# Hot-tap convolution issued product by product, three PSUM banks for the products, early attention inside the last products, last sample tiles ahead of the cross scores, 18 filler matmuls

## The chip, the cores and the metric

The kernel runs on all 8 cores of one Trainium2 chip. Four images are computed, two cores to an image; each core computes everything of its image up to the last block and then its own half of the positions. The metric is the device time in microseconds of the slowest core. TensorE is called PE, VectorE DVE, ScalarE ACT, GpSimd POOL and SyncE SP, as in the profile.

## What is computed

Four blocks run one after the other on x of 4 x 128 x 32 x 32 (128 channels, 1024 positions):

```python
x = L0(x)   # attention with 32 reduced channels, projected back, + x
x = L1(x)   # 1x1 conv to 32 channels, deformable 3x3 conv, 1x1 conv back, + x, relu
x = L2(x)   # attention with 16 query/key channels, gamma * out + x
x = L3(x)   # group norm, attention with 128 channels, projection, (x + h) / sqrt(2)
# the deformable conv of L1, and the attention of L2:
off = conv3x3(h, woff) + boff                    # 9 taps: y, x and a mask each
samp = bilinear(h, y, x) * sigmoid(mask)         # 4 corners a tap and position
out = einsum('bckhw,ock->bohw', samp, w2) + b2
attn = softmax(einsum('bnq,bqm->bnm', q, k))     # 1024 x 1024
out = einsum('bcm,bnm->bcn', v, attn)
```

## The kernel before

The work is written out by hand: every engine has one program (a `@block` function) in which small functions of the same name stand in a fixed order, and semaphores tie them together. An engine works its list strictly in that order, so a function that waits holds up all that stands behind it. The positions are cut into 8 tiles of 128 and two halves of 512.

**The deformable convolution.** Of the 9 taps, 5 are gathered by DMA: `got` gets 8 tiles x 5 taps, 40 indirect DMAs from POOL (L461), in groups of four, each group waiting until the one before has landed. DVE weighs and adds the corners (`l1_samples`, L1607 to L1615), PE turns the tile (`l1_turn`, L712), ACT copies it, PE multiplies by w2 (`l1_conv2`, L719). The other 4 taps, the hot ones, are done on PE: for each tap and half (8 products, numbered 0 to 7) DVE writes one-hot columns (`l1_hot`, L1559, 8 chunks), PE multiplies the table by them (`l1_gather`, L669, 24 matmuls of 512 columns, three for each chunk), PE spreads the corner weights over the rows (`l1_spread`, L690), ACT copies the spread, DVE multiplies both (`l1_product`, L1601), and PE folds the product into the convolution (`l1_conv2_hot`, L701), four products at a time. Product 0 lies in PSUM bank b1, the others take turns in c0 and c1. The result goes through `l1_conv2` on ACT, `l1_conv3` on PE (L734), `l1_end` on DVE and ACT, in three groups: tiles 0 to 3, 4 and 5, 6 and 7.

**The attention of L2.** Tiles 0 to 3 are ready first, and their attention among themselves is the early part: `l2_project(0)` (L750, L754), `l2_scores` (L767) with the maxima on DVE (L1637), `l2_shift_early` (L525), whose rows ACT copies into q2 so that the exponent needs no subtraction, `l2_shifted_early` (L780) with its exponentials on ACT, and `l2_values_early` (L789). The cross part is the scores of tiles 4 to 7 against the rest (`l2_cross_keys` L803, `l2_cross_queries` L813), of which only the maxima are kept. After `l2_shift(1)` and `l2_shift(0)` (L525 again, on all rows) the shifted scores and values run without further dependence on L1. `keep_warm(bank, count)` (L480) issues matmuls of the identity by itself whose result nobody reads.

What sets the order around the change is thus the list of each engine, the PSUM banks (a0 a1 b0 b1 c0 c1 d0 d1, of 512 columns) and the landing of the gathers.

## Time and profile before

| | us |
|---|---|
| median of 3 runs | 193.87 (193.25 to 195.49) |
| the profiled execution | 192.12 |
| its span, slowest core (core 3) | 190.3 |
| spans of the 8 cores | 184.2 to 190.3 |
| PE busy, core 3 | 168.5 (89%) |
| DVE, ACT, POOL busy | 104.4, 78.4, 49.2 |

The span runs from the first to the last instruction of a core; the device time has 1.8 us more around it. Busy time of an engine is summed over its instructions; a busy PE may be a PE at its lower clock, which the granted clock tells (1.0 is 2.4 GHz, 0.5 is 1.2 GHz, a figure between is a mean over time at both).

### The profile page before, as it was taken

The page shows a single profiled execution, that of the slowest core. Times are in us where ns is not written, and L with a number is a line of the kernel's source. Part 1 is how long each engine was busy: PE and PEld are TensorE (multiplying, and loading weights), DVE is VectorE, ACT ScalarE, POOL GpSimd, SP SyncE. Part 2 cuts the span into 40 slices and gives each one's busy share as a digit, 9 for nine tenths or more (in the row PEclk, how much of TensorE's full clock was granted, in tenths as well). Part 3 has the DMA queues.
Part 4 walks back from the last instruction along what each step waited for, and adds up shares of the span by engine and source line. Part 5 has one row for each costly group of instructions (what it writes and reads, how often), then busy time and mean ns, then how long its engine had stood idle before and what let it go on. Part 6 is the DMA issues. An engine that isn't in the chain of part 4 may idle for free.

```text
span 190.3 us, 2905 instructions; the slowest of 8 cores (184.2 to 190.3 us)
## 1 busy us (share of the span) xinstructions
PE 168.5 (89%) x1096; PEld 104.1 (55%) x1096; DVE 104.4 (55%) x249; ACT 78.4 (41%) x158; POOL 49.2 (26%) x58
## 2 busy tenths in 40 slices
PE   6799999988999789999988619969789999799994
PEld 1375542875544234444434305956555997378993
DVE  0679850367986699747117820364482027766531
ACT  2665475366422210110116116342406576466550
POOL 3013000002655573485566550000600003000000
PEclk9999999999999969999999985596679999999999
DMA  4260000002111110111111110000000000000001
GB/s 106 70 242 0 3 0 0 0 7 55 45 41 38 45 41 27 47 35 34 45 41 41 40 45 3 0 0 0 0 0 3 0 0 0 5 0 0 0 3 55
DMA packets 2640, 5.32 MB, mean 28 GB/s; under 512 B 834, under 2 KB 1474, under 8 KB 2498
## 3 DMA queue, kind: packets, MB, share of 16 engines
q0 software_dynamic: 1280, 2.62, 4.6%
q1 hardware_dynamic: 1058, 1.99, 3.4%
q10 hardware_dynamic: 288, 0.52, 0.8%
q8 instruction: 9, 0.15, 0.3%
q14 instruction: 5, 0.04, 0.1%
HBM read 4.61 MB, written 0.52 MB: 27 GB/s over the span
## 4 chain that ended last, share of the span: by engine, by line
PE 72%; DMA 6%; ACT 6%; DVE 6%; another core or an unknown queue 4%; issue 3%; DVEq 1%; ACTq 0%; SPq 0%
PE pc L669 18%; PE pd L934 4%; DMA wts<-weights_dram 3%; DMA x<-x_dram 3%; PE pq L652 3%; PE pq L547 3%; PE pc L561 2%; PE pd L561 2%; PE pq L921 2%; PE pq L841 2%; PE pa L841 2%; PE pq L734 2%; PE pq L719 2%; ACT cells L1185 2%
## 5 line engine op out<-in xcount | busy, mean ns | idle before, releaser
L461 POOL DMA_INDIRECT got<-cell_table,rows_all x40 | 40.3, 1008 | 56.0 <-DMA cell_table<-tabS 30.5
L669 PE MATMUL pc<-hots,table 128*128 128x512 bf16 x168 | 39.4, 387 | 1.9 <-DVE product L1601 1.9
L669 PEld LDWEIGHTS pc<-hots,table 128*128 128x128 bf16 x168 | 16.4, 100 | 20.7 <-DVE product L1601 2.2
L1559 DVE TENSOR_SCALAR hots<-asked,wts 128x512 bf16<-128x512 f16 x64 | 19.2, 370 | 0.5 <-issue 0.3
L1125 ACT ACTIVATE spread<-pa 128x512 f32<-128x512 f32 x8 | 4.8, 597 | 30.7 <-PE pa L690 24.7
L1166 ACT ACTIVATE expT<-pq 128x512 f32<-128x512 f32 x16 | 8.8, 598 | 5.2 <-PE pq L547 5.0
L1601 DVE TENSOR_TENSOR product<-pc,spread 128x512 f32<-128x512 f32 x7 | 4.8, 690 | 9.2 <-ACT spread L1125 9.2
L1623 DVE SCALAR_TENSOR_TENSOR x<-pq,bn_s,x 128x256 f32<-128x256 f32 (+1 forms) x3 | 1.7, 573 | 14.1 <-PE pq L734 14.1
L468 POOL TENSOR_SCALAR got<-x,gbv 128x512 f32<-128x512 f32 x2 | 3.1, 1564 | 21.1 <-ACT x L1238 21.1
L934 PE MATMUL pd<-hots 128*128 128x128 f32 x64 | 7.8, 275 | 0.0
L472 POOL TENSOR_SCALAR hots<-x,wts 128x512 f32<-128x512 f32 x1 | 1.8, 1818 | 22.0 <-DVE x L1699 22.0
L934 PEld LDWEIGHTS pd<-hots 128*128 128x128 f32 x64 | 7.5, 192 | 0.0
L1607 DVE TENSOR_TENSOR weighed<-got,corner_w 128x640 f32<-128x640 f32 x8 | 6.5, 814 | 0.0
L652 PE MATMUL pq<-hots,table 128*128 128x512 bf16 x24 | 6.0, 381 | 0.5 <-DVE hots L1559 0.5
L712 PE MATMUL pa<-wts,samples 128*80 128x128 f32 x16 | 3.5, 305 | 3.2 <-DVE samples L1615 3.2
L547 PE MATMUL pq<-q,k 128*128 128x256 f32 (+1 forms) x24 | 6.2, 357 | 0.0
L841 PE MATMUL pa<-vT,expT 128*128 128x129 f32 x32 | 6.2, 274 | 0.0
L1672 DVE RECIPROCAL inv<-pa 128x1 f32<-128x1 f32 x2 | 0.3, 168 | 10.5 <-PE pa L841 10.5
L480 PE MATMUL pa<-ident 128*128 128x512 bf16 x19 | 6.0, 445 | 0.0
L547 PEld LDWEIGHTS pq<-q,k 128*128 128x128 f32 x24 | 3.5, 188 | 4.3 <-ACT expT L1166 2.7
L1125 ACT ACTIVATE q<-pq 32x256 fp32r<-32x256 f32 (+1 forms) x4 | 1.9, 480 | 9.5 <-remote 7.9
L841 PEld LDWEIGHTS pa<-vT,expT 128*128 128x128 f32 x32 | 5.5, 191 | 0.3
(314 smaller groups left out, 342.5 us busy)
## 6 DMA issues: line engine op xcount, KB each, us to landing
wts<-weights_dram SPq DMA_DIRECT2D x1, 1260.0 KB, 6.4
got<-cell_table,rows_all POOLq DMA_INDIRECT x40
x<-x_dram ACTq DMA_DIRECT2D x2, 256.0 KB, 5.5
cell_table<-tabS SPq DMA_DIRECT2D x4, 64.0 KB, 1.7
out_dram<-hots SPq DMA_DIRECT2D x1, 128.0 KB, 1.8
out_dram<-hots SPq DMA_DIRECT2D x2, 64.0 KB, 1.6
wts<-weights_dram SPq DMA_DIRECT2D x1, 96.5 KB, 5.5
wts<-weights_dram SPq DMA_DIRECT2D x1, 71.0 KB, 5.0
```

The costliest lines, as they stand in the source:

```text
L461: nc.gpsimd.indirect_dma_start(got[:, t, k, :], None, table, bass.IndirectOffsetOnAxis(ap=rows_all[:, at:at + 1], axis=0)).then_inc(got_se ...
L480: nc.tensor.matmul(bank, ident16[:, :], ident16[:, None, :].to_broadcast([P, 4, P]), start=True, stop=True)
L547: last = nc.tensor.matmul(e0_bank(e)[:, n * width:(n + 1) * width], k0[:, tile(j)], q0[:, queries], start=True, stop=True)
L561: last = nc.tensor.matmul(to, vT0[:, j, :], expT0[:, j, tiles(first, end)], start=pair == 0, stop=pair == TILES // 2 - 1)
L652: last = nc.tensor.matmul(gathered_bank(0), table16[:, k, n, :], hots[:, 0, k, :], start=k == 0 and n == 0, stop=k == TCHUNKS - 1 and n == ...
L669: last = nc.tensor.matmul(gathered_bank(i), table16[:, k, n, :], hots[:, i % SLOTS, k, :], start=k == 0 and n == 0, stop=k == TCHUNKS - 1 ...
L841: last = nc.tensor.matmul(oz_bank(m), weights, vT[:, j, :], start=j == 0, stop=j == TILES - 1)
L934: last = nc.tensor.matmul(o3_bank(t), probsT[:, t % 2, tile(j)], v3T[:, j, :], start=j == 0, stop=j == TILES - 1)
L1125: return nc.scalar.activation(to, bank, ACT.Copy)
L1166: nc.scalar.activation(expT0[:, keys.start:keys.stop, tiles(*GROUPS0[e0_group(e)])], e0_bank(e).rearrange("p (j n) -> p j n", j=len(keys)) ...
L1559: nc.vector.tensor_scalar(hots[:, i % SLOTS, k, :], asked[:, a, half(h)], wt("cell_ids")[:, k:k + 1], None, ALU.is_equal).then_inc(hot_rea ...
L1607: nc.vector.tensor_tensor(weighed[:, :, :].rearrange("p k (c r) -> p (k c) r", r=R), got[:, t, :, :].rearrange("p k (c r) -> p (k c) r", r=R),
```

## The change

- **Product by product.** `l1_conv2_hot` takes one product (4 of the 16 matmuls in code) instead of four, and DVE's `l1_product` waits for the folding of the product four before it instead of for the whole first half.
- **Three banks.** Products lie in b1, c0, c1, b1, c0, c1, c0, c1. `l1_gather(i)` waits for product 0, 1, 2, 4, 5 for i = 3 to 7 where it waited for 1, 2, 3, 4, 5. So `w3_bank` becomes a0 for groups 1 and 2, and `oe_bank` uses b1 for a0.
- **Order on PE.** The folding, the turns and the early attention stand inside the gathers of the last products; `l2_scores(0)` and `(1)` come ahead of the last two chunks of product 7. 18 filler matmuls into c0 stand around the early shift and the shifted scores; of 5 in a0 between the cross scores 2 are left, in b0. `l1_turn(7)` and `l1_conv2(2)` stand ahead of nearly all cross scores.
- **Order on DVE and ACT.** `l1_samples(0)` comes ahead of product 0, `l1_samples(6)` and `(7)` ahead of `l2_project(1)`; the copies follow.
- `acc` moves into the space of `table_rest`. The constants HOTS, HOT, `dma_taps`, `turn_rows` and `product_of` make the number of hot taps a choice by half; with HOTS = (4, 4) taps, DMAs and shapes are those of before.

No number of matmuls changes but the fillers: 13 more. No DMA is added or moved.

On PE, from the spread of product 1 to the middle of product 4; `pq` holds b0 and b1, `pc` c0 and c1. Before:

```order
L690 MATMUL pa<-weightsT,turn_sel 128x512
L669 MATMUL pc<-hots,table 128x512 x9
L690 MATMUL pa<-weightsT,turn_sel 128x512
L712 MATMUL pa<-wts,samples 80x128 x2
L669 MATMUL pc<-hots,table 128x512 x24
L690 MATMUL pa<-weightsT,turn_sel 128x512
L712 MATMUL pa<-wts,samples 80x128 x2
L669 MATMUL pc<-hots,table 128x512 x15
L701 MATMUL pq<-product,wts 32x128 x16
L669 MATMUL pc<-hots,table 128x512 x9
```

and now:

```order
L706 MATMUL pa<-weightsT,turn_sel 128x512
L726 MATMUL pa<-wts,samples 80x128 x2
L685 MATMUL pq<-hots,table 128x512 x12
L706 MATMUL pa<-weightsT,turn_sel 128x512
L715 MATMUL pq<-product,wts 32x128 x4
L685 MATMUL pq<-hots,table 128x512 x12
L685 MATMUL pc<-hots,table 128x512 x9
L715 MATMUL pq<-product,wts 32x128 x4
L726 MATMUL pa<-wts,samples 80x128 x2
L706 MATMUL pa<-weightsT,turn_sel 128x512
L685 MATMUL pc<-hots,table 128x512 x15
```

Three of the four single foldings (L715) stand between the chunks, the first turn (L726) stands before the gather of product 3, and that gather goes to `pq` instead of `pc`.

On PE, from the projection of tiles 0 to 3 to the first values of the early attention. Before:

```order
L750 MATMUL pd<-x,wts 128x512
L754 MATMUL pd<-wts,x 128x128 x4
L669 MATMUL pc<-hots,table 128x512 x9
L690 MATMUL pa<-weightsT,turn_sel 128x512
L712 MATMUL pa<-wts,samples 80x128 x2
L767 MATMUL pd<-k,q 128x512 x4
L701 MATMUL pq<-product,wts 32x128 x16
L525 MATMUL pq<-ident,shift_early 32x128 x4
L712 MATMUL pa<-wts,samples 80x128 x2
L780 MATMUL pd<-q,k 128x512 x2
L719 MATMUL pq<-samplesT,wts 32x128 x4
L780 MATMUL pd<-q,k 128x512 x2
```

and now:

```order
L715 MATMUL pq<-product,wts 32x128 x4
L685 MATMUL pc<-hots,table 128x512 x6
L706 MATMUL pa<-weightsT,turn_sel 128x512
L782 MATMUL pd<-k,q 128x512 x2
L726 MATMUL pa<-wts,samples 80x128 x2
L715 MATMUL pq<-product,wts 32x128 x4
L496 MATMUL pc<-ident 128x512 x10
L541 MATMUL pq<-ident,shift_early 32x128 x4
L496 MATMUL pc<-ident 128x512 x4
L795 MATMUL pd<-q,k 128x512 x2
L715 MATMUL pq<-product,wts 32x128 x4
L726 MATMUL pa<-wts,samples 80x128 x2
```

The last six matmuls of product 7 stand after the first scores, and the fillers (L496) stand on both sides of the early shift (L541) and among the shifted scores (L795).

On DVE, from the end of group 1 (tiles 4 and 5) to the cross maxima. Before:

```order
L1623 SCALAR_TENSOR_TENSOR x<-pq,bn_s,x 128x256
L1607 TENSOR_TENSOR weighed<-got,corner_w 128x640
L1611 TENSOR_TENSOR weighed<-weighed 128x5x64
L1615 TENSOR_TENSOR samples<-weighed 128x160
L1459 SCALAR_TENSOR_TENSOR k<-pc,wts,k 32x256
L1459 SCALAR_TENSOR_TENSOR q<-pc,wts,q 32x256
L1645 TENSOR_TENSOR used_early<-shift_early 128x4
L1650 TENSOR_REDUCE neg_parts<-pc 128x4
L1607 TENSOR_TENSOR weighed<-got,corner_w 128x640
L1611 TENSOR_TENSOR weighed<-weighed 128x5x64
L1615 TENSOR_TENSOR samples<-weighed 128x160
L1655 TENSOR_REDUCE neg_parts<-pd 128x1
```

and now:

```order
L1632 TENSOR_TENSOR weighed<-got,corner_w 128x640
L1636 TENSOR_TENSOR weighed<-weighed 128x5x64
L1641 TENSOR_TENSOR samples<-weighed 128x160
L1649 SCALAR_TENSOR_TENSOR x<-pa,bn_s,x 128x256
L1632 TENSOR_TENSOR weighed<-got,corner_w 128x640
L1636 TENSOR_TENSOR weighed<-weighed 128x5x64
L1641 TENSOR_TENSOR samples<-weighed 128x160
L1483 SCALAR_TENSOR_TENSOR k<-pc,wts,k 32x256
L1483 SCALAR_TENSOR_TENSOR q<-pc,wts,q 32x256
L1671 TENSOR_TENSOR used_early<-shift_early 128x4
L1676 TENSOR_REDUCE neg_parts<-pc 128x4
L1649 SCALAR_TENSOR_TENSOR x<-pa,bn_s,x 128x256
```

Tile 7's samples (the second group of L1632, L1636 and L1641) moved ahead of the low parts of the projection (L1483) and of the first cross maximum (L1676).

The diff, cut:

```diff
@@ constants
-HOT_TAPS = 4
-DMA_TAPS = TAPS - HOT_TAPS
+HOTS = (4, 4)
+HOT = (5, 6, 7, 8, 4)[:HOTS[1]]
+HOT_TAPS = len(HOT)
+DMA_TAPS = TAPS - HOTS[0]
+def dma_taps(t):
+    return TAPS - HOTS[t // 4]
...
-        product = sb("product", [P, HOT_TAPS, HALF])
+        product = sb("product", [P, SLOTS, HALF])
...
         def gathered_bank(i):
-            return b1 if i == 0 else (c0, c1)[(i - 1) % 2]
+            return (b1, c0, c1, b1, c0, c1, c0, c1, c0)[i]
...
-        w3_bank = b1
+        def w3_bank(g):
+            return (b1, a0, a0)[g]
...
         def oe_bank(t):
-            return (a0, d1)[t % 2][:, 0:C + 1]
+            return (b1, d1)[t % 2][:, 0:C + 1]
...
+        def product_of(i):
+            return (0, i) if i < HOTS[0] else (1, i - HOTS[0])
@@ PE
                 elif i <= 2:
-                    pe.wait_ge(asked_ready, copied(2, i - 1))
-                elif i >= 3:
-                    pe.wait_ge(product_ready, i - 1)
+                    pe.wait_ge(asked_ready, (copied(2, 0), PRODUCTS)[i - 1])
+                else:
+                    pe.wait_ge(product_ready, (1, 2, 3, 5, 6, 7)[i - 3])
...
-            def l1_conv2_hot(h):
-                pe.wait_ge(product_ready, (h + 1) * HOT_TAPS)
-                if h == 1:
+            def l1_conv2_hot(i):
+                h, a = product_of(i)
+                pe.wait_ge(product_ready, i + 1)
+                if h == 1 and a == 0:
                     pe.wait_ge(h2_ready, 1)
-                for a in range(HOT_TAPS):
-                    for n in range(4):
-                        last = nc.tensor.matmul(h2_bank(n), wt("w2_hot")[:, quarter(a)], product[:, a, tile(n)],
-                                                start=a == 0, stop=False)
+                for n in range(4):
+                    last = nc.tensor.matmul(h2_bank(n), wt("w2_hot")[:, quarter(a)], product[:, i % SLOTS, tile(n)],
+                                            start=a == 0, stop=False)
                 last.then_inc(conv_hot_mm, 1)
...
                     pe.wait_ge(x2_added, g)
-                    pe.wait_ge(shifte_done, 1)
+                    pe.wait_ge(spread_ready, PRODUCTS)
...
                     pe.wait_ge(expe_done, EARLY)
-                    pe.wait_ge(product_ready, PRODUCTS)
...
+            l1_conv2_hot(6)
+            keep_warm(c0, 10)
             l2_shift_early()
-            l1_turn(5)
+            keep_warm(c0, 4)
             l2_shifted_early(0)
             l2_shifted_early(1)
...
@@ DVE
-                if i >= HOT_TAPS:
-                    dve.wait_ge(conv_hot_mm, 1)
+                if i >= SLOTS:
+                    dve.wait_ge(conv_hot_mm, i - SLOTS + 1)
...
             l3_weights()
+            l1_samples(0)
             l1_product(0)
             l1_hot(3)
             l1_product(1)
-            l1_samples(0)
             l1_hot(4)
...
```

## Rows read from the trace of the kernel before

**Rows 1.** The cores: span and mean granted clock
```profile
core 3: 190.3 us, clock 0.937
...
core 5: 189.2 us, clock 0.908
...
core 7: 189.0 us, clock 0.910
```

**Rows 2.** The page's forty slices: TensorE busy, its granted clock
```profile
PE   6799999988999789999988619969789999799994
...
PEclk9999999999999969999999985596679999999999
```

**Rows 3.** Core 7 by stretches: us, busy per engine, clock, DMA
```profile
core 7: us, PE busy (x) PEld busy (x) DVE busy (x) ACT busy (x) POOL busy (x), PEclk, DMA share, GB/s
68.00:100.50 32.50, 29.82 (x180) 13.80 (x180) 20.35 (x52) 5.69 (x12) 19.48 (x20) 1.00 0.13 40
100.50:111.00 10.50, 7.69 (x62) 4.22 (x62) 8.42 (x16) 4.09 (x7) 6.27 (x6) 0.93 0.13 38
111.00:120.00 9.00, 8.84 (x36) 6.84 (x37) 2.13 (x5) 4.05 (x9) 1.89 (x2) 0.51 0.08 24
120.00:132.00 12.00, 10.05 (x57) 7.07 (x56) 6.45 (x11) 3.86 (x11) 1.21 (x1) 0.77 0.00 0
132.00:142.00 10.00, 8.01 (x32) 5.05 (x31) 5.96 (x11) 1.79 (x4) 1.91 (x2) 0.67 0.00 0
142.00:189.00 47.00, 42.51 (x292) 35.19 (x289) 19.43 (x45) 27.08 (x56) 1.81 (x1) 0.98 0.02 7
```

**Rows 4.** Core 7, TensorE in order of time: start, us, line, idle
```profile
67.55 0.39 PE L690 MATMUL pa<-weightsT,turn_sel 48*128 48x512 bf16 x1
69.42 2.12 PE L669 MATMUL pc<-hots,table 128*128 128x512 bf16 x9 [1.48 <-DVE product L1601]
...
72.04 5.34 PE L669 MATMUL pc<-hots,table 128*128 128x512 bf16 x24
77.32 0.39 PE L690 MATMUL pa<-weightsT,turn_sel 48*128 48x512 bf16 x1
77.63 0.42 PE L712 MATMUL pa<-wts,samples 128*80 128x128 f32 x2
...
81.22 1.08 PE L701 MATMUL pq<-product,wts 128*32 128x128 f32 x32
...
100.54 1.13 PE L750 MATMUL pd<-x,wts 128*128 128x512 f32 x2 [1.29 <-ACT x L1238]
...
109.47 0.61 PE L525 MATMUL pq<-ident,shift_early 128*32 128x128 bf16 x4 [0.47 <-DVE shift_early L1466]
...
115.90 2.09 PE L789 MATMUL pa<-vT,expT 128*128 128x129 f32 x8
...
120.50 1.06 PE L789 MATMUL pa<-vT,expT 128*128 128x129 f32 x8
...
125.55 0.42 PE L712 MATMUL pa<-wts,samples 128*80 128x128 f32 x2 [1.95 <-DVE samples L1615]
...
131.58 1.06 PE L750 MATMUL pq<-x,wts 128*128 128x256 f32 x2
...
141.63 0.61 PE L525 MATMUL pa<-ident,shift_all 128*32 128x128 bf16 x4
```

**Rows 5.** Core 7, VectorE: the last samples
```profile
123.71 0.81 DVE L1607 TENSOR_TENSOR weighed<-got,corner_w 128x640 f32<-128x640 f32 x1
...
125.17 0.33 DVE L1615 TENSOR_TENSOR samples<-weighed 128x160 f32<-128x160 f32 x1
```

**Rows 6.** Core 7, GpSimd: its last gather
```profile
112.44 0.94 POOL L461 DMA_INDIRECT got<-cell_table,rows_all  x1 [0.27 <-issue]
```

**Rows 7.** Core 7, the gathers' queue between 114 and 115 us
```profile
q0 software_dynamic: 32, 0.07, 22.9%
```

**Rows 8.** Core 3, ScalarE: the early shift's copy
```profile
113.56 0.59 ACT L1125 ACTIVATE q<-pq 32x512 fp32r<-32x512 f32 x1 [7.93 <-remote]
```

More of the change, by code:

```diff
@@ L453, in _ @@
             for t in range(TILES):
-                for k in range(DMA_TAPS):
-                    at = t * DMA_TAPS + k
-                    if at and at % PACE == 0:
+                for k in range(dma_taps(t)):
+                    at, issued = t * DMA_TAPS + k, sum(map(dma_taps, range(t))) + k
+                    if issued and issued % PACE == 0:
                         if k:
@@ L711, in l1_turn @@
                 for g in range(TURNS):
-                    last = nc.tensor.transpose(samplesT_bank[:, tile(g)], samples[:, t % 2, g * TR:(g + 1) * TR], ident)
+                    last = nc.tensor.transpose(samplesT_bank[0:turn_rows(t, g), tile(g)], samples[:, t % 2, g * TR:g * TR + turn_rows(t, g)], ident)
                 last.then_inc(st_mm, 1)
@@ L1553, in l1_hot @@
             def l1_hot(i):
-                h, a = divmod(i, HOT_TAPS)
+                h, a = product_of(i)
                 if i >= SLOTS:
```

143 lines of the change are left out of this document (78 added, 65 removed).

## The prediction

> **What bounds the kernel now.** I read four views, in this order.
>
> First the cores. The slowest, core 3, takes 190.3 us, but cores 5 and 7 stand 1.1 and 1.3 us behind it [rows 1]. The time is that of the slowest core, so a gain counts only as far as all three have it. The profiled execution took 192.12, 1.8 over its span, and the median of the three runs is 193.87, so I put 3.6 us on a span to get a median.
>
> Second the slices of the page: PE is at nine tenths or more through most of the gathers and in the last block, and its granted clock falls below full mainly between slices 24 and 29, that is 114 to 143 us [rows 2]. The part before and the part behind run at full clock.
>
> Third the stretches of core 7, which has no wait of the unexplained kind (below) and which I use for the sum. In 68 to 100.5 PE is busy 29.82 of 32.5 us at clock 1.00, while DVE has 20.35: the hot gathers are bound by PE. In 111 to 120 PE is busy 8.84 of 9.0 at clock 0.51, in 120 to 132 it is 10.05 of 12 at 0.77, in 132 to 142 8.01 of 10 at 0.67 [rows 3]. Those 31 us are the early attention and the cross scores, and more than half of them run at 1.2 GHz.
>
> Fourth PE in order of time on core 7 [rows 4]. The places to see: a wait of 1.48 us for product 1 ahead of the gather of product 3, 1.29 us ahead of the projection of tiles 0 to 3, the first values at 115.90 in 2.09 us and the same ones at 120.50 in 1.06 (the price of the lower clock), and 1.95 us for the last samples at 125.55. The lower clock comes behind 100.5 to 111, where PE was busy only 7.69 of 10.5 us [rows 3]: it waits for x2, for the maxima of each score and for the early shift.
>
> **The change, step by step**, with 0 at the end of the spread of product 1, 67.94 on core 7 (the next gather begins at 69.42 after its wait of 1.48) [rows 4].
>
> Bank b1 for product 3. Its gather needs only product 0, which DVE finished before it turned to product 1. The 1.48 goes. What is late next would be the one-hot columns of product 3; DVE does them right behind product 0, now some 0.4 us later because tile 0's samples stand ahead, and PE has the turn of tile 0 to do first. I count no new wait. Gain 1.5.
>
> Single foldings. The 32 records of the folding take 1.08 [rows 4]; now they come in four parts of a fourth each. Same work, gain 0; each waits for a product that is at least half a gather old. The wait of DVE for a free product slot is now product by product and never last.
>
> Samples 3 come behind the one-hot columns of product 6, and the spread of product 4 comes later on PE than the turn of tile 2, so the turn of tile 3 waits some 0.6 us. Loss 0.6.
>
> Projection of tiles 0 to 3. The 1.29 idle ahead of it is the time in which DVE and ACT make x2 [rows 4]. Now the spread and nine gather matmuls (9 x 0.22 = 2.0 us; 24 take 77.32 - 72.04 = 5.28) stand in it. The wait goes, gain 1.3. In all, the projection starts at +28.9 where it started at +32.6; of the 3.7, 1.3 is only that six gather matmuls and two parts of the folding have changed sides of it.
>
> Early attention. Seven more us of gathers, scores, spread and turn follow, and PE reaches the fillers at about +36.3. The maxima end and the early shift is ready on DVE at +37.6. Ten fillers of 0.22 end at +38.5, so they overshoot by 0.9; four more cover the ACT copy of 0.6 and overshoot by 0.3. Early shift at +38.5, that is 106.4 against 109.47. The point of the stretch: PE has hardly a gap from 0 to here, so I expect the granted clock to stay 1.00, as it did in the first row of rows 3. Then shifted scores, folding, turn, convolution, values at full clock: 1.06 for each set of values instead of 2.09 for the first ones [rows 4]. With the projection between them PE is through the third set at +47.6.
>
> The last samples. Here a new bound comes in. POOL's chain of gathers is not touched: it issued its last at 112.44 and packets still run between 114 and 115 [rows 6, 7]. The weighing and adding take 125.50 - 123.71 = 1.8 us [rows 5]. So the turn of tile 7 can't come before about 115 + 1.8 = 116.8, +48.9, and PE waits 1.3 us there. I take 116.85 against 125.55: gain 8.7. This number rests on the gathers, not on the PE sum; PE could even be 1.3 us later.
>
> What waits behind it: the turn of tile 7 now stands ahead of nearly all cross scores on PE, and its samples ahead of the low parts of the projection on DVE, so keys and queries of tiles 4 and 5 cannot start before +50. From this turn to the projection of group 2 it was 6.03 us (125.55 to 131.58) [rows 4]. Now the first keys, the first queries and the last values stand in it too (about 2 us at full clock, double at the lower), and three fillers (0.7 to 1.3) and half the waits do not. At full clock I work out 6.0, at the lower one 8.2. I take 6.2: gain so far 8.5.
>
> From that projection to the late shift: 10.05 us (131.58 to 141.63) [rows 4], the same functions in the same order on PE. One maximum moves behind the low parts on DVE, where DVE waited anyway. No change; with the clock kept it may give back 1.9, by the same halving. Behind the late shift nothing differs: 47 us, clock 0.98 [rows 3].
>
> **Sum.** Core 7: 189.0 - 8.5 = 180.5; core 5, with the same chain: 189.2 - 8.5 = 180.7. Core 3 gains more, since it has lost 4 us in a wait of ACT ahead of the early shift's copy (7.93 idle, from something the profile calls remote) [rows 8]; it starts earlier, and drops below them. Slowest 180.7, so 9.6 below 190.3, profiled 182.5, median 180.7 + 3.6 = **184.3**.
>
> **The rivals.**
> *The clock is kept to the late shift.* 6.0 and 8.1 instead of 6.2 and 10.05: 182.2. For it: PE has little idle until +48. Against it: in 120 to 132, with 10.05 of 12 busy, the clock was 0.77 [rows 3], and the new order leaves the same gaps between cross scores and maxima.
>
> *The clock falls in the early attention all the same*, because of the short waits at the shift and the exponentials. Then the values, the projection and the fillers take twice as long; from +38.5 some 9.1 us at full clock become about 13.6, of which 1.3 was waiting for the gathers anyway: 3.2 later, **187.5**, and up to 190 if the stretch behind runs low too (8.2 for 6.2). For it: 100.5 to 111 had clock 0.93 with PE idle for 2.8 us [rows 3]. Against it: the fillers stand in just those gaps.
>
> *The wait of ACT comes back* on core 5 or 7. It was worth 4 us on core 3 [rows 8], and its cause isn't visible; fillers and the wait for the gathers cover about 2. 186 to 189.
>
> *The new order moves waits and does not remove them* (the change doesn't do what it says): DVE, in order, holds the maxima and the one-hot columns back behind samples that aren't there yet. The largest such place is the last gather; for the gain to vanish it must land 8.7 us later than it did, and nothing delays POOL. 190 to 194.
>
> *Slower: PE's dense stretch loses clock on all cores.* The place is the whole of it: in the 32.5 us before and the 47 us at the end PE is busy 29.82 + 42.51 = 72.3 us at 1.00 and 0.98 [rows 3], and the change makes the first of the two longer and denser on eight cores at once. If a limit then grants a mean clock of c, 72.3/c - 72.3 is added. The point from which it decides is c = 0.88 (9.6 us, the whole gain); at 0.80 it is 18 us and 202. Against it: eight cores are dense together in the trace already, and the granted clock of that stretch is 1.00 without a third level.
> The Trainium skill has a rule that says this would happen (TensorE: Matmul & The Clock Gate, section "Seeing it yourself"): when three cores of a die or more run dense matmuls, a peak-current limiter takes the die to 13/16 of the clock. By that rule the time would be 72.3 x 16/13 - 72.3 = 16.7 later, 201, an estimate from that page. By this rule the trace does not agree: the 1.00 of rows 3 is measured with all eight cores busy.
>
> **How the numbers follow.** The forecast (184.3, by itself 183 to 186) 0.48; clock kept to the end 0.15; clock falls early 0.18; the wait of ACT 0.08; no gain to speak of 0.07; slower 0.04. The range reaches from 181.3 (clock kept, less a microsecond for an earlier gather) to 190, and leaves out the last two and the ends. A change within 1% (1.9 us) is about what a measurement can't tell from none. Faster by more than 1% 0.90, within 1% 0.06, slower 0.04.
>
> **What would show each step.** In the profile of the changed kernel: no wait ahead of the gather of product 3; the early shift about 38.5 us behind the spread of product 1; granted clock 1.00 through the first values, and these at about 1.06 for eight records; the turn of tile 7 waiting for samples 1 to 2 us, and those for DMA; 10 us from the projection of group 2 to the late shift, with the clock low. I would be wrong if the clock is low before the values, if the turn of tile 7 stands well behind 49 us, or if the end behind the late shift is longer than 47 us.

## The result and the profile after

The changed kernel takes **185.40 us** (median of 4 runs, 184.65 to 211.11) beside 194.28 for the kernel before (4 runs, 193.25 to 195.49). The ratio of comparable runs is **0.953, 95% interval 0.940 to 0.967**: faster by 3.3 to 6.0%. Some executions of any kernel here are longer, with cores of one die at a lower clock than the others (211.11 is one); ratios leave them out, medians and ranges hold them, and where too few others are left no ratio is given. Predicted were 184.3, range 181.3 to 190.

The profiled execution took 185.12. Its cores, which answer to [rows 1]:

```profile
core 1: 183.3 us, clock 0.948
...
core 5: 175.8 us, clock 0.981
core 6: 181.5 us, clock 0.945
core 7: 181.6 us, clock 0.927
```

The slowest is 7.0 us below the 190.3 of before, and 1.8 lie around the span as before. Core 5 stands out: 5.8 us faster than core 7 and at a higher clock, though up to the middle of the program the two run alike. The page's slices of core 1 answer to [rows 2]:

```profile
PE   6769999998899999999879998985899997999994
...
PEclk9975999999999999999999999999789999988887
```

The low digits between slices 24 and 29 are gone but for two, and there is a new feature: the last five slices are eights and a seven, where before they were nines. The low digits in slices 2 and 3 stand long before the products; more on them below. The stretches of core 7, for [rows 3] (us, busy time per engine, granted clock in the last column but two), and then the last one of core 5:

```profile
core 7: us, PE busy (x) PEld busy (x) DVE busy (x) ACT busy (x) POOL busy (x), PEclk, DMA share, GB/s
68.00:98.00 30.00, 29.67 (x185) 13.64 (x185) 19.19 (x46) 7.48 (x14) 17.51 (x19) 1.00 0.15 43
98.00:106.00 8.00, 8.00 (x52) 3.58 (x51) 5.17 (x10) 1.81 (x4) 4.45 (x5) 1.00 0.12 34
106.00:117.00 11.00, 10.29 (x84) 7.67 (x84) 5.60 (x12) 6.78 (x17) 3.36 (x4) 1.00 0.09 25
117.00:124.00 7.00, 4.93 (x32) 3.99 (x31) 4.00 (x7) 2.58 (x6) 3.12 (x2) 0.99 0.00 0
124.00:134.00 10.00, 9.64 (x41) 5.85 (x41) 5.03 (x9) 3.17 (x7) 0.00 (x0) 0.67 0.01 2
134.00:180.00 46.00, 43.96 (x269) 37.21 (x267) 19.44 (x44) 24.04 (x50) 1.82 (x1) 0.83 0.02 5
```
```profile
134.00:180.00 46.00, 37.31 (x262) 31.40 (x260) 19.38 (x44) 23.01 (x49) 1.82 (x1) 1.00 0.02 7
```

Through the early attention (98 to 117) PE is busy 18.29 of 19 us at clock 1.00, where 111 to 120 stood at 0.51 before. But the last stretch has 0.83 on core 7 and 1.00 on core 5. PE is busy 6.65 us longer there for nearly the same instructions. The mean of 0.83 comes from a third level of the granted clock, 0.81, which holds from 138 us to the end on this core and which the trace of before shows on no core. PE of core 7 in order of time answers to [rows 4]; its spread of product 1 ends at 64.94 (64.55 + 0.39), which is my zero:

```profile
68.12 0.43 PE L715 MATMUL pq<-product,wts 128*32 128x128 f32 x8
68.48 2.76 PE L685 MATMUL pq<-hots,table 128*128 128x512 bf16 x12
...
87.02 0.41 PE L726 MATMUL pa<-wts,samples 128*80 128x128 f32 x2 [0.33 <-DVE samples L1641]
...
94.47 1.02 PE L765 MATMUL pd<-x,wts 128*128 128x512 f32 x2
...
102.50 2.33 PE L496 MATMUL pc<-ident 128*128 128x512 bf16 x10
104.77 0.40 PE L541 MATMUL pq<-ident,shift_early 128*32 128x128 bf16 x4
105.09 1.04 PE L496 MATMUL pc<-ident 128*128 128x512 bf16 x4
...
110.42 1.16 PE L803 MATMUL pq<-vT,expT 128*128 128x129 f32 x8
...
114.21 0.38 PE L726 MATMUL pa<-wts,samples 128*80 128x128 f32 x2
...
120.32 0.59 PE L765 MATMUL pq<-x,wts 128*128 128x256 f32 x2
...
129.93 0.61 PE L541 MATMUL pa<-ident,shift_all 128*32 128x128 bf16 x4
```

The gather of product 3 (68.48) and the projection of tiles 0 to 3 (94.47) have no wait in front of them. The first set of early values takes 1.16 and not 2.09 (on core 3, where the clock falls for 3 us, it takes 1.81). The turn of tile 7 (114.21) has no wait either. VectorE and GpSimd of the same core, for [rows 5, 6]:

```profile
111.70 0.83 DVE L1632 TENSOR_TENSOR weighed<-got,corner_w 128x640 f32<-128x640 f32 x1 [0.69 <-DMA got<-cell_table,rows_all]
...
113.17 0.33 DVE L1641 TENSOR_TENSOR samples<-weighed 128x160 f32<-128x160 f32 x1
```
```profile
109.23 0.94 POOL L477 DMA_INDIRECT got<-cell_table,rows_all  x1 [0.27 <-issue]
```

The rows of tile 7 reach VectorE at +46.8, the samples are ready at +48.56, and PE turns them at +49.27: a slack of 0.7 us. ScalarE's unexplained wait [rows 8] is now on core 1, and at an earlier place, the first activation of the convolution:

```profile
94.92 0.46 ACT L1256 ACTIVATE h<-pq,bn_t,bn_s 128x128 f32<-128x128 f32 x1 [4.11 <-remote]
```

PE waits 1.10 us for it, and core 1 is the slowest.

To compare kernels I read six points on each of the eight cores of each profile, in us from the end of the spread of product 1, and take the median over the cores. They are worked out from PE's rows as above; "tail" is from the late shift to the end of the span, and the last column is the median of the kernel's runs.

| kernel | first projection | early shift | first values | turn of tile 7 | third projection | late shift | tail | median time |
|---|---|---|---|---|---|---|---|---|
| before | 32.8 | 41.6 | 48.2 | 58.1 | 63.8 | 74.3 | 47.2 | 194.28 |
| changed | 29.9 | 40.2 | 45.9 | 50.0 | 56.4 | 66.0 | 49.2 | 185.40 |
| e1_no_fill | 29.8 | 39.0 | 45.6 | 50.4 | 56.7 | 66.0 | 46.9 | 182.99 |
| e2_before_fill | 32.7 | 41.7 | 47.4 | 55.9 | 62.3 | 72.3 | 46.9 | 193.92 |
| e3_banks | 32.0 | 41.1 | 47.2 | 56.7 | 62.8 | 72.9 | 47.1 | 194.52 |
| e4_late_last | 30.1 | 40.4 | 46.3 | 54.1 | 59.5 | 69.9 | 47.1 | 187.48 |
| e5_after_again | 29.9 | 40.1 | 46.0 | 50.1 | 56.2 | 65.2 | 46.8 | 183.35 |
| e6_double_fill | 29.9 | 42.4 | 49.8 | 53.6 | 59.7 | 69.1 | 46.9 | 186.18 |
| e7_two_banks | 30.9 | 40.1 | 46.5 | 51.4 | 57.5 | 66.7 | 47.3 | 184.97 |
| e8_best | 30.0 | 39.2 | 46.1 | 51.0 | 56.0 | 64.3 | 46.4 | 181.28 |
| e9_best_gaps | 30.0 | 39.3 | 44.7 | 49.5 | 55.0 | 63.5 | 46.8 | 181.15 |
| e10_gaps_only | 29.9 | 39.1 | 44.6 | 49.5 | 56.2 | 65.4 | 47.2 | 185.31 |
| e11_scores_late | 30.0 | 40.1 | 46.5 | 50.5 | 56.7 | 66.0 | 46.8 | 184.06 |
| e12_values_first | 30.4 | 39.6 | 44.9 | 50.1 | 54.7 | 64.0 | 46.7 | 181.44 |

So the change brings 8.3 us up to the late shift and gives 2.0 back in the tail.

The zero itself isn't the same on every core. It lies between 63.1 and 67.6 us in the profile of the changed kernel, with a median of 65.1 in both kernels, and one thing that makes it late is a longer stretch at 1.2 GHz between 9 and 20 us, long before the products. Core 7 has its zero at 67.94 before (granted clock 0.91 over the first 60 us) and at 64.94 now (0.97), and again at 67.78 when the changed kernel ran once more (0.91). The slowest core of the changed kernel, core 1, is one with a late zero, 67.58.

### The profile page after: what moved, and what is told of

Same layout as the page of the kernel before. It is cut to its first block, busy times and chain, and to the rows that moved or that the text cites. A ratio compares the mean times of both kernels' runs of the same rounds, so it can differ in the third digit from the quotient of the medians.

```text
span 183.3 us, 2934 instructions; the slowest of 8 cores (175.8 to 183.3 us)
## 1 busy us (share of the span) xinstructions
PE 167.9 (92%) x1111; PEld 103.0 (56%) x1111; DVE 104.8 (57%) x249; ACT 78.2 (43%) x158; POOL 48.0 (26%) x58
## 4 chain that ended last, share of the span: by engine, by line
PE 76%; DMA 7%; DVE 6%; ACT 5%; another core or an unknown queue 2%; issue 2%; DVEq 1%; ACTq 0%; SPq 0%
PE pc L685 13%; PE pd L948 5%; DMA wts<-weights_dram 4%; PE pq L668 3%; PE pq L563 3%; DMA x<-x_dram 3%; PE pq L685 3%; PE pq L935 2%; PE pc L577 2%; PE pc L496 2%; PE pd L577 2%; PE pq L855 2%; PE pa L855 2%; PE pq L496 2%
## 5 line engine op out<-in xcount | busy, mean ns | idle before, releaser
L477 POOL DMA_INDIRECT got<-cell_table,rows_all x40 | 39.1, 978 | 58.2 <-DMA cell_table<-tabS 32.8
L685 PE MATMUL pc<-hots,table 128*128 128x512 bf16 x144 | 33.3, 380 | 0.0
L685 PEld LDWEIGHTS pc<-hots,table 128*128 128x128 bf16 x144 | 13.4, 98 | 16.3 <-issue 1.9
L948 PE MATMUL pd<-hots 128*128 128x128 f32 x64 | 9.2, 308 | 0.0
L1149 ACT ACTIVATE samplesT<-pa 80x256 f32<-80x256 f32 x8 | 3.0, 376 | 14.4 <-PE pa L726 14.1
L948 PEld LDWEIGHTS pd<-hots 128*128 128x128 f32 x64 | 8.9, 223 | 0.0
L1625 DVE TENSOR_TENSOR product<-pc,spread 128x512 f32<-128x512 f32 x6 | 4.2, 692 | 5.9 <-ACT spread L1149 5.4
L1632 DVE TENSOR_TENSOR weighed<-got,corner_w 128x640 f32<-128x640 f32 x8 | 6.5, 818 | 0.1
L1506 DVE TENSOR_REDUCE neg_max<-pd 128x1 f32<-128x1024 f32 x4 | 4.9, 1224 | 2.0 <-PE pd L535 2.0
L1506 DVE TENSOR_REDUCE neg_max<-pa 128x1 f32<-128x1024 f32 x4 | 4.9, 1220 | 1.8 <-PE pa L535 1.8
L817 PE MATMUL pc<-k,q 96*128 96x128 f32 x22 | 3.2, 278 | 2.9 <-ACT vT L1149 2.2
```

The source lines that it names most:

```text
L477: nc.gpsimd.indirect_dma_start(got[:, t, k, :], None, table, bass.IndirectOffsetOnAxis(ap=rows_all[:, at:at + 1], axis=0)).then_inc(got_se ...
L685: last = nc.tensor.matmul(gathered_bank(i), table16[:, k, n, :], hots[:, i % SLOTS, k, :], start=k == 0 and n == 0, stop=k == TCHUNKS - 1 ...
L948: last = nc.tensor.matmul(o3_bank(t), probsT[:, t % 2, tile(j)], v3T[:, j, :], start=j == 0, stop=j == TILES - 1)
L1149: return nc.scalar.activation(to, bank, ACT.Copy)
L1506: nc.vector.tensor_reduce(neg_max0[:, t:t + 1], s0_pair(t)[:, :], axis=X, op=ALU.max, negate=True)\
```

## The experiments

Runs e1 to e4 shared one chip, e5 to e8 a second, e9 to e12 a third; the kernel before took 193.98 on the first, 193.49 on the second, 192.89 and 193.55 on the third.

### Without fillers

```diff
-            keep_warm(c0, 10)
             l2_shift_early()
-            keep_warm(c0, 4)
...
-            keep_warm(c0, 2)
```

> The changed kernel without the 18 fillers around the early shift and the shifted scores; all else as changed. Theory (the fillers keep PE's clock at 2.4 GHz through the early attention): without them PE stands idle for about 3 of the 7 us around the early shift, the granted clock falls to 0.5 before the first values, and the late shift comes 3 to 5 us later, counted from the spread of product 1 (68 to 70 us for the 65.0 of core 7 with them). Time 188 to 190. Rival (the new order alone carries the gain, and the short gaps do no harm): the same 65 us or, since the fillers overshoot, 1 us less; time 184 to 185.5.

Measured: 182.99 (180.87 to 184.81), ratio 0.953 (0.931 to 0.975). Core 2, PE around the early shift:

```profile
102.73 0.40 PE L541 MATMUL pq<-ident,shift_early 128*32 128x128 bf16 x4 [1.24 <-DVE shift_early L1486]
103.80 0.73 PE L795 MATMUL pd<-q,k 128*128 128x512 f32 x2 [0.68 <-ACT q L1145]
...
109.30 2.09 PE L803 MATMUL pq<-vT,expT 128*128 128x129 f32 x8
```

The mechanism is there: with the waits of 1.24 and 0.68 left open the clock falls behind them, and the values take 2.09 again, on five of eight cores partly or in full. The gain is not. The early shift comes 1.2 us earlier, the low clock takes that back by the third projection, and the late shift is at +66.0 in both kernels. The tail has no 0.81 here. The theory that the fillers carry 3 to 5 us of the gain falls. The rival is right on the path, in the median, and too high on the time, by 1 us and more.

The change adds 18 fillers and takes 3 away, so it has 15 more than the kernel before, and not 13; this run has 3 fewer.

### Fillers in the kernel before

```diff
+            keep_warm(d0, 5)
             l2_project(0)
...
             l2_scores(1)
+            keep_warm(b1, 2)
             l2_scores(2)
+            keep_warm(b1, 3)
             l2_scores(3)
             l1_conv2_hot(1)
+            keep_warm(b1, 2)
             l2_shift_early()
+            keep_warm(c0, 4)
```

> The kernel before with 16 fillers in the gaps that its PE has: 5 ahead of the projection of tiles 0 to 3, 2 and 3 between the early scores, 2 ahead of and 4 behind the early shift; no order changed. Theory (the clock is the larger part of the gain): the granted clock stays 1.00 through the values, the stretch from the shifted scores to the end of group 1's values shrinks by 3 to 5 us, time 189.5 to 191. Rival (the reordering is the gain; fillers alone only cost their own length): 193 to 195.5.

Measured: 193.92 (190.77 to 209.36), no difference from 193.98. The values are at 1.16 on five of eight cores and the late shift is 2 us earlier in the median. But the slowest cores are the three on which ScalarE waited 5.7 to 7.8 us for the unexplained cause at the early shift's copy. The kernel before has three such cores too (6.2 to 7.9 us), so like can be set beside like. On the five cores without the wait the late shift goes from 74.1 to 70.5 in the median, 3.6 us; on the three with it from 77.3 to 76.2. So the theory is right on a core that doesn't stall, where the full clock is worth 3.6 us in the old order, and the rival on the time, which the stalled cores set.

### Three banks alone

```diff
-            return b1 if i == 0 else (c0, c1)[(i - 1) % 2]
+            return (b1, c0, c1, b1, c0, c1, c0, c1)[i]
```

with the banks of the pointwise product and of the early values moved out of the way.

> The kernel before with three banks for the products (b1, c0, c1, b1, ...) and the bank moves that they need, but its own order on every engine. Theory: the wait of 1.48 us ahead of the gather of product 3 goes and nothing else; the projection of tiles 0 to 3 starts 31.1 us behind the spread of product 1 for 32.6. Time 192.3 to 193.3. Rival (PE only waits later, for the one-hot columns or for a product further on): no difference, 193.9 to 194.3.

Measured: 194.52 (192.56 to 203.97). The first projection is 0.8 us earlier and the late shift 1.4, in the median over the cores. That is half of what the theory had for the projection, and the rival says why: the wait of 1.48 is gone, but PE comes to the turn of tile 0 early and waits there. Core 1:

```profile
68.24 0.42 PE L713 MATMUL pa<-wts,samples 128*80 128x128 f32 x2 [0.82 <-DVE samples L1617]
```

The time again shows nothing, since cores 5 and 7 end last (191.5 and 190.7) with ScalarE's long wait. Core 7:

```profile
111.39 0.59 ACT L1127 ACTIVATE q<-pq 32x512 fp32r<-32x512 f32 x1 [7.90 <-remote]
```

### Last tiles back behind the first cross scores

```diff
-            l1_turn(7)
-            l2_cross_keys(4)
-            l1_conv2(2)
             l2_values_early(3)
-            l1_conv3(2)
+            l2_cross_keys(4)
             l2_cross_queries(4)
+            l1_turn(7)
             l2_cross_keys(5)
+            l1_conv2(2)
+            l1_conv3(2)
```

in the changed kernel, and the same on VectorE and ScalarE.

> The changed kernel with the last tiles put back behind the first cross scores on PE, DVE and ACT (values, keys and queries of tile 4, then the turn of tile 7, keys 5, the convolution of group 2). Theory (putting the last tiles first saves DVE's chain of sample, convolution, x2 and projection from standing behind cross work): the projection of group 2 starts 2 to 3 us later than 55.4 us behind the spread of product 1, time 187 to 188. Rival (the same work on PE in another order, the gathers having landed): within 0.7 us of the changed kernel.

Measured: 187.48 (185.90 to 188.52), ratio 0.969 (0.935 to 1.004), late shift at +69.9. The time is the theory's, and the rival falls. Third projection and late shift come 3.1 and 3.9 us later than in the changed kernel, so this order is worth somewhat more than expected, and it is the largest single part. Core 0 shows what holds the turn back:

```profile
116.76 0.42 PE L726 MATMUL pa<-wts,samples 128*80 128x128 f32 x2 [2.00 <-DVE samples L1641]
```

VectorE of the same core says why:

```profile
114.32 0.69 DVE L1676 TENSOR_REDUCE neg_parts<-pc 128x4 f32<-128x512 f32 x1 [0.99 <-PE pc L817]
114.93 0.81 DVE L1632 TENSOR_TENSOR weighed<-got,corner_w 128x640 f32<-128x640 f32 x1
```

The gathered rows were there (no wait ahead of `weighed`), but VectorE works in order and first waits 0.99 us for PE's keys of tile 4, since their maximum stands ahead of the samples.

### The changed kernel again

Unchanged, on the second chip.

> The changed kernel, unchanged, on the chip of the runs below. Theory A (its TensorE is so dense with the fillers in that the granted clock drops to 0.81 in its last third, on most cores): 0.81 stretches of 18 us and more on at least five cores again, mean clock of a core 0.93 to 0.95, stretch from the late shift to the end 48 to 52 us, median 184.5 to 186. Theory B (the 0.81 of the first profile was that chip's or that execution's): no 0.81 here, tail 47, median 182 to 183.5.

Measured: 183.35 (183.09 to 184.23), ratio 0.955 (0.946 to 0.964). No 0.81 on any core; the last stretch of core 7 answers to the 0.83 above:

```profile
134.00:179.80 45.80, 41.24 (x285) 34.50 (x283) 19.35 (x44) 26.67 (x56) 1.82 (x1) 1.00 0.02 7
```

Late shift and tail are 65.2 and 46.8, and the time is 2.0 us less: theory B. The same program has the third level in the profile from the first chip and not in the one from the second. One profile of each can't tell chip from execution.

### Twice the fillers

```diff
-            keep_warm(c0, 10)
+            keep_warm(c0, 20)
```

and 8, 4 and 4 for 4, 2 and 2.

> The changed kernel with 36 filler matmuls of 0.21 us in the place of 18 (20, 8, 4 and 4). Theory A (fillers push TensorE into the 0.81 clock): up to the late shift 1.5 to 3 us more, since they now overrun the waits that they stand in, and 0.81 on all eight cores, from 136 us on, tail 50 to 52, median 188 to 190. Theory B (the clock of the tail has nothing to do with them): the same 1.5 to 3 us more up to the late shift and nothing else, median 186.5 to 188, with 0.81 on as many cores as in the changed kernel beside it. Theory C (fillers bring a shorter path): no more than the changed kernel, 185.

Measured: 186.18 (185.27 to 187.40), ratio 0.967 (0.956 to 0.979). No core has 0.81 and the tail is 46.9, though this kernel has the most matmuls of all. The late shift is 3.95 us later than in the run above: 18 fillers of 0.22 us each. Theory A falls on its clock part; theory B is right in kind and too low in size (1.5 to 3 us): every filler that stands past its wait is paid in full. The median of the times rises by 2.8 us only, the profiled execution by 3.7 (183.09 to 186.80).

```profile
101.03 4.49 PE L496 MATMUL pc<-ident 128*128 128x512 bf16 x20
105.45 0.40 PE L541 MATMUL pq<-ident,shift_early 128*32 128x128 bf16 x4
```

### Two banks in the new order

```diff
-            return (b1, c0, c1, b1, c0, c1, c0, c1, c0)[i]
+            return (b1, c0, c1, c0, c1, c0, c1, c0, c1)[i]
...
-                    pe.wait_ge(product_ready, (1, 2, 3, 5, 6, 7)[i - 3])
+                    pe.wait_ge(product_ready, i - 1)
```

in the changed kernel without fillers.

> The changed kernel without fillers and with the products back in two banks in turn, so that each gather from product 3 on waits for the DVE product two before it; the order of the work is as in the changed kernel. Theory A (the third bank takes a wait of some 1.5 us out of the path, and it is the new order alone that brings the rest): 1 to 2 us over the 183.0 of the kernel without fillers, 184 to 185, with a wait on the DVE product ahead of the gather of product 3 again. Theory B (the order alone does it; the wait moves to where the work waits anyway): within 0.5 us, 182.5 to 183.5, the late shift at +66. Theory C (with the early attention inside the last products the banks matter more than before, at the gathers of products 5 to 7): 186 to 188.

Measured: 184.97 (182.47 to 190.79). The wait is back (core 5), and beside e1_no_fill the first projection is 1.1 us later and the late shift 0.6:

```profile
65.57 2.76 PE L685 MATMUL pc<-hots,table 128*128 128x512 bf16 x12 [1.14 <-DVE product L1621]
```

Theory A is right on the wait and the path is at its low end: the third bank is worth 0.6 to 1.1 us. The time can't tell A from B, with runs from 182.47 up and a longer tail on two cores. This kernel has no filler at the early attention, and still shows 0.81 for 22 us on cores 0 and 1, with tails of 50.2 and 49.2 against 46.4 to 47.6 on the others. So fillers are not what sets off the third level.

### Three waits shortened

```diff
-            l2_cross_queries(5)
-            keep_warm(b0, 2)
             l2_project(2)
+            l2_cross_queries(5)
             l2_cross_keys(6)
```

Besides, the keys of tiles 6 and 7 don't wait for ScalarE's copy of the values (the late shift does), and the keys of tile 7 go to `pq`, so they need no maximum of tile 6. No fillers at the early attention.

> The changed kernel without fillers, with the third projection ahead of the fifth tile's cross queries (and no warm matmuls ahead of it), the keys of tiles 6 and 7 not waiting for ScalarE's copy of the values (that wait stands at the late shift), and the keys of tile 7 in banks of their own, so that they don't wait for VectorE's reduction of tile 6. By the trace without fillers: 1.2 us from the projection, 0.4 from the copy's wait, 0.5 from the banks, of the path from the third projection to the late shift (10 us before), 1.5 to 2.1 in all: median 181 to 181.5, late shift at +64.2. Rival (VectorE's chain of reductions bounds this stretch, and closes up on itself): 0.8 to 1.2 us, 182. Rival (denser TensorE brings the 0.81 clock back): tail 48 to 50 in the place of 47, 183 to 184.

Measured: 181.28 (180.66 to 183.19) beside 183.35 for the changed kernel on the same chip. Late shift at +64.3, as expected to 0.1, and 1.8 us earlier than in e1_no_fill, which has the same fillers left out. In the changed kernel the place reads (core 7)

```profile
123.07 0.86 PE L817 MATMUL pc<-k,q 96*128 96x128 f32 x6 [1.71 <-ACT vT L1149]
```

### Fillers only as long as the waits

```diff
+            keep_warm(c0, 5)
             l2_shift_early()
+            keep_warm(c0, 3)
```

in the kernel just above, and then in the changed kernel without its 18.

> The kernel of three shortened waits (no fillers, third projection early, keys of tile 7 in banks of their own) with 8 fillers put back, only as many as the two waits at the early shift are long: 5 (1.05 us) ahead of it in the wait of 1.23, 3 behind it in the wait of 0.68. Theory A (fillers inside waits cost nothing and keep the clock): granted clock 1.00 through the early values on most cores, early shift still at +39.2, and the turn of tile 7 at +49.0, where it waits 0.5 to 1.5 us for its gathers, whose samples came at +49.1 to +49.3 in the kernels before this one; late shift at +62.3 to +62.8 (64.25 without), median 179.5 to 180.5. Theory B (fillers in waits bring no more than they cost): late shift at +64, 181 to 181.5. Theory C (a denser TensorE sets off the 0.81 clock in the tail): tail 48 to 51 in place of 46.5, 183 to 185.

> The changed kernel with 8 fillers in the place of 18, inside the waits at the early shift (5 and 3; none among the early scores and values). Theory A (each filler that overruns its wait costs its 0.21 us, and those inside it keep the clock): early shift at +39.1 (40.1 with 18), third early value set 1.9 us earlier, but the turn of tile 7 waits for its gathers at +48.9 to +49.2, so that only about 1 us of this is kept: late shift at +64.5 to 65 (65.2 with 18, 66.0 with none), median 182 to 183. Theory B (it takes all 18 to hold the clock): the clock falls to 1.2 GHz again among the early values, late shift at +66, 183. Theory C (no gathers in the way): late shift at +63.3, 181.

Measured: 181.15 (180.47 to 181.63) and 185.31 (the four are 181.98, 183.64, 186.98 and 189.71). In both the clock holds through the first values (on all cores but one in the second) and these come 1.0 to 1.5 us earlier than without fillers. But the turn of tile 7 comes no earlier than +49.5 in either: the wait that I had predicted appears now. Core 7 of the second, VectorE and then PE:

```profile
112.42 0.83 DVE L1630 TENSOR_TENSOR weighed<-got,corner_w 128x640 f32<-128x640 f32 x1 [1.96 <-DMA got<-cell_table,rows_all]
113.32 0.49 DVE L1634 TENSOR_TENSOR weighed<-weighed 128x320 f32<-128x320 f32 x1
113.89 0.33 DVE L1639 TENSOR_TENSOR samples<-weighed 128x160 f32<-128x160 f32 x1
```
```profile
114.27 0.42 PE L726 MATMUL pa<-wts,samples 128*80 128x128 f32 x2
```

VectorE waits 1.96 us for the gathered rows, and PE starts 0.05 us behind the samples. So fillers gain 0.6 us at the late shift here (against e1_no_fill) and 0.7 in the other kernel (against e8_best), and the time doesn't show it. By the late shift both kernels lie between theories A and B, by the time the first is B's. On core 0 of e9_best_gaps PE waits 1.22 us at this turn, and behind it the granted clock stands at its lower level, 1.2 GHz, for 17 us (last column but two):

```profile
110.00:112.00 2.00, 1.60 (x14) 1.38 (x12) 0.95 (x2) 1.63 (x5) 0.00 (x0) 1.00 0.12 33
112.00:129.00 17.00, 15.27 (x60) 12.25 (x61) 10.02 (x16) 3.73 (x10) 3.12 (x2) 0.56 0.00 0
```

Its late shift is at +67.2, and core 3, with a wait of 0.62 there, is at +65.9, against 62.3 to 63.6 on the other six. That the wait is what drops the clock is only a guess so far: core 4 waited 0.75 at the same place and kept it until +59.6.

### Early scores together, behind the last gather

```diff
-            l2_scores(0)
-            l2_scores(1)
             l1_conv2_hot(5)
             l1_gather(7, 6)
             l1_spread(7)
-            l2_scores(2)
-            l2_scores(3)
             l1_turn(4)
+            l2_scores(0)
...
+            l2_scores(3)
```

in the changed kernel without fillers.

> The changed kernel without fillers, with the four early score products together behind the gather, the spread of product 7 and the turn of tile 4, where the kernel before has them, in the place of two inside the last gather and two behind it. Theory A (the scores inside the gather give VectorE its four maxima early, so that the wait at the early shift is short): that wait goes from 1.2 to 2.4 to 3 us, early shift at +40.5 (39.04 without fillers), late shift at +67.3 to 67.8 (66.02), the granted clock falls to 1.2 GHz there on all cores, median 184.5 to 185.5. Theory B (other work fills in, and the turn of tile 7 is set by its gathers): early shift later by 1.5 us but the late shift within 0.5 us of 66.0, median 183 to 183.5.

Measured: 184.06 (183.36 to 185.84), ratio 0.956 (0.942 to 0.971). The early shift is 1.1 us later and the late shift at +66.0, as with the scores inside the gather. Theory B holds for the path: this part of the change moves the early shift and nothing that ends last. (184.06 and 182.99 are from two chips, and the slowest core of the profile, core 1, began its products 4.7 us behind the median core.)

### Values ahead of the turn of tile 7

```diff
+            l2_values_early(3)
             l1_turn(7)
             l2_cross_keys(4)
             l1_conv2(2)
-            l2_values_early(3)
+            l2_cross_queries(4)
             l1_conv3(2)
-            l2_cross_queries(4)
```

in the kernel with 8 fillers and three shortened waits.

> The kernel with fillers only in the waits at the early shift, with the fourth set of early values ahead of the turn of tile 7 (its 0.9 us stands in the wait for that tile's gathers), and the cross queries of tile 4 between the two products of group 2, where the values were. Theory A (the wait of 0.6 to 1.2 us at that turn is what drops the granted clock to 1.2 GHz behind it on two of eight cores, for 17 us): no wait over 0.4 us at the turn of tile 7, the clock at 1.00 from there to the cross products of tile 6 on all cores, turn of tile 7 at +49.5 as before (its gathers set it), late shift at +62.5 to +63.5 on every core (63.5 median, 67.2 and 65.9 on the two), slowest span 2 us less, 179 to 180 us. Theory B (that clock falls by something else): two or more cores fall again, 181. Theory C (the wait moves: the second product of group 2 now waits for ScalarE's activation): late shift 0.5 to 1 us later on all cores, 181.5 to 182.

Measured: 181.44 (179.09 to 186.14). Core 0:

```profile
113.07 0.42 PE L726 MATMUL pa<-wts,samples 128*80 128x128 f32 x2 [0.98 <-DVE samples L1640]
114.15 0.66 PE L818 MATMUL pc<-k,q 96*128 96x128 f32 x4 [0.66 <-DVE q L1482]
```
```profile
111.00:114.70 3.70, 2.05 (x16) 1.57 (x15) 2.77 (x6) 1.55 (x5) 0.00 (x0) 1.00 0.00 0
114.70:124.90 10.20, 9.79 (x46) 8.12 (x44) 6.89 (x10) 2.74 (x6) 3.12 (x2) 0.61 0.00 0
```

Core 0 still waits at the turn and its clock falls behind it. But the clock falls for 10 us or more on cores 1, 3 and 4 as well, where PE does not wait at the turn at all, and on core 2, where it waits 0.36. What they have in common with core 0 is the wait of 0.50 to 0.66 for VectorE ahead of the keys, and core 6 has that too (0.62) and keeps the clock for another 8 us. So theory A falls: the wait at the turn is not what drops the clock, and theory B is left, without a cause for it. Five cores fall for 10 us or more in this kernel against two in the one before. The late shift is 0.5 us later in the median, though no core loses 4 us, and so the slowest span is the 179.3 of theory A all the same, not by its mechanism.

No gain over e8_best and e9_best_gaps, which with 181.3 and 181.2 are the fastest kernels here: some 12 us below the kernel before and 2 below the changed one.

## Why the prediction was right, and where it was not

The time fell within 1.1 us of the forecast, and that is luck in part, since two errors have opposite signs. The slowest span was forecast at 180.7 and is 183.3, 2.6 us more; the 3.6 us put on a span to get a median were 2.1 this time, 1.5 less. Core 7, on which the sum was made, has a pair of its own: its zero came 3.0 us earlier than the sum took from the kernel before (64.94 for 67.94), its tail was 4.3 us longer, and its span is 181.6 for 180.5. By the prediction's own steps, on core 7:

- **Bank b1 for product 3, projection, single foldings, turn of tile 3.** The waits of 1.48 and 1.29 are gone, that at the turn of tile 3 is 0.33 (0.6 predicted; up to 0.65 on other cores). Projection at +29.5, predicted +28.9. Of the 0.6 lost, the single foldings took 0.4, a term that was put at 0: eight records hold PE for 0.36 us (68.12 to 68.48), four times up to here, where the 32 together held it for 1.01 (81.22 to 82.23 in the kernel before). The terms as listed also add up to 3.5 and not 3.7, and no folding changed sides of the projection, only the six gather matmuls. The third bank has a measured price now, 0.6 to 1.1 us in this order, where the term said 1.5.

```profile
82.23 2.12 PE L669 MATMUL pc<-hots,table 128*128 128x512 bf16 x9
```

- **Early attention.** Early shift at +39.8, predicted +38.5. This term was mis-sized, with all of PE's way to it: 0.6 us are lost up to the projection and 0.7 behind it. The clock did stay 1.00, on seven of eight cores, and the values took 1.16. What I made of it was wrong by omission: the fillers' own overrun takes away what the clock gives. It is 1.2 us at the early shift (40.2 against 39.0 without fillers) and 0.35 up to the first values (5.65 us from the early shift to them on core 7, 5.30 with five fillers fewer on core 7 of e10_gaps_only). Without fillers the path is as long.
- **The last samples.** Predicted at +48.9, measured +48.56. The 1.3 us of waiting at the turn of tile 7 did not come, because PE was 1.7 us later than my sum (+49.3 for +47.6). It was there as soon as PE was earlier (e9, e10, e12), so the bound was rightly placed and was the second last, by 0.7 us.
- **Turn to third projection** 6.11 us (6.2), **third projection to late shift** 9.61 (10.05). Both right, with the clock at 1.2 GHz for 6.8 us of the second. Their sum puts the late shift at +65.0, where the forecast has 65.15.
- **Behind the late shift nothing differs: 47 us.** This step failed. It was 51.7 on core 7, 48.9 on core 1, and 46.8 to 47.1 on cores 4 and 5 only. The cause is the third clock level on six cores. With 47 us on all cores, core 1 would end at 181.4 and the time be 183.5 (2.1 us on the span, as measured); the second chip, without the third level, gave 183.35.
- **ScalarE's wait.** It came on core 1 (4.11 us, 1.10 of it on PE), which I had as a rival at 0.08 and as 2 us or more. In the old order the stalled cores waited 6 to 8 us at the early shift's copy, some of them also at the first activation `h` of the convolution; in the new order ten of eleven profiles have only the first wait, 3.7 to 4.7 us on one to four cores. So the second wait went with the new order. The prediction counted that gain on core 3 alone ("core 3 gains more") and gave no reason for it. Why the wait went, and what either wait is for, is open.

The rival of the lost clock was half right: at the time of the prediction every row said 1.00 or 0.98 in the dense stretches, and in the changed kernel's first dense stretch it was still 1.00. It was the tail that lost clock, at 0.83 on core 7, and it cost 4.9 us (51.7 against 46.8 on core 5). For a mean of 0.83 over the whole tail the rival's own formula gives 42.51/0.83 - 42.51 = 8.7 us; it took all of PE's busy time to be on the path. The Trainium skill describes such a limit (TensorE: Matmul & The Clock Gate, section "Seeing it yourself"), with 13/16 of the clock for a whole die when three of its cores or more run dense matmuls. The level agrees, 0.81. I had written that the trace does not agree with the rule; for the trace of before that stands, for the chip it does not. The extent differs still: on cores 4 to 7 two fell, at 138 us, and two did not; cores 0 to 3 fell 23 us later than these two; and with the changed kernel on a second chip none fell. The measurements decide for this kernel: a risk of 2 us in the time.

**Where the 8.3 us up to the late shift are from.** Last tiles ahead of the cross work 3.9 (e4); third bank 0.6 to 1.4 (e7, e3); scores inside the gather 0 (e11); fillers 0 to 0.8 (e1, e5). The rest, some 2 to 4 us, is left for the gathers and the foldings product by product, which put work in the 1.29 us ahead of the projection and leave less of it behind. That part wasn't tried alone, since the banks and slots of the products hang on it, so this is argued and not shown.

The parts need not add up either, for the clock is worth a different sum in each order: fillers bring 3.6 us to an unstalled core of the kernel before and at most 0.8 to the changed one. Around the early attention all eight cores of the kernel before stand at 1.2 GHz for 10 to 14 us. In the new order without any filler there (e1_no_fill) five cores do so at the values, for 3 to 10 us, one for 3 us ahead of them, and two not at all. So some of the rest may well be clock that the new order keeps by itself.

## What to carry to other kernels

A filler matmul costs nothing as long as it stands inside a wait, and its full 0.22 us past that; count fillers against each wait, and look for the bound that comes next (here the gathers, 0.7 us behind) before paying for the clock. In an engine that works in order, move the producer of the last input ahead of work that only that input's consumers could delay: of the two reorderings that were taken back alone, this was the one that paid, 3.9 us. When a forecast holds the end of a program constant, check it on the profile core by core: a sum that is right to the microsecond up to there says nothing of the clock behind.

## What the runs showed that was not expected

- A third level of the granted clock, 0.81, in three of fourteen profiles: the changed kernel on the first chip it ran on (43 us on cores 6 and 7, 18 to 21 on cores 0 to 3), e7_two_banks (23 and 22 us on cores 0 and 1) and e10_gaps_only (3.9 us on cores 0 and 1). It doesn't follow how dense the kernel is: the one with 36 fillers didn't have it. Nor is it sure that it needs the change: in one execution of the kernel before on the second chip, of which there is no trace, cores 0 to 3 have mean clocks of 0.81 to 0.87 and the time is 205.44. What sets it off stays open.
- The stretch at 1.2 GHz behind the turn of tile 7 is 3 to 17 us long, also on cores that run the same rows with the same waits: in e9_best_gaps cores 1 and 3 wait 0.57 and 0.62 us at the turn and 0.67 and 0.66 ahead of the keys, and are low for 3.4 and 17.1 us. Their late shifts are 3.6 us apart. No wait that I tried accounts for it.
- In the new order ScalarE waits 3.7 to 4.7 us at one place in the program, on up to four cores and only ever on those of one die in a profile, with no releaser that the profile can name.
